# Attention heads: four row-score halves in front of the subtraction of the maxima, and the product with the inverse sums one step earlier

### What does this kernel compute?

```python
space_dot = jnp.einsum('bhqd,bhkd->bhqk', q_hyp, k_hyp)
time_dot = q_time * jnp.swapaxes(k_time, -1, -2)
attn_logits = -(space_dot - time_dot) / math.sqrt(HD)
attn = jax.nn.softmax(attn_logits, axis=-1)
out = jnp.einsum('bhqk,bhkd->bhqd', attn, v_tan)
```

### Which lines change?

On TensorE the third row-score half of a pair moves from between the subtraction of the maxima and the outputs, and the fourth from behind the outputs, to places in front of the subtraction. The turned scores of the second tile are cut into their two halves so that row scores and turned scores alternate. On VectorE `weighted`, the product of the head before with its inverse sums, moves from the step c == 5 into the step c == 4, right behind `inverses`.

```diff
-            def turned_scores(b, hd, c, first=False):
+            def turned_scores(b, hd, c, first=False, halves=(0, 1)):
 
                 if not first:
                     pe.wait_ge(s_exp, b * TILES + hd * TB + c - 1)
-                for u, bank in enumerate(logit_banks(c)):
+                for u in halves:
+                    bank = logit_banks(c)[u]
                     nc.tensor.matmul(bank, qkT[0:KP, H + hd, c * P:(c + 1) * P],
                                      qkT[0:KP, hd, u * HALF:(u + 1) * HALF], start=True, stop=False)
...
+                    row_scores_ahead(b, hd, c, left, 0)
                     turned_scores(b, hd, c, first and c == 0)
-                    row_scores_ahead(b, hd, c, left, 0)
-                    turned_scores(b, hd, c + 1, first and c == 0)
                     row_scores_ahead(b, hd, c, left, 1)
+                    turned_scores(b, hd, c + 1, first and c == 0, (0,))
+                    row_scores_ahead(b, hd, c + 1, left, 0)
+                    turned_scores(b, hd, c + 1, True, (1,))
+                    row_scores_ahead(b, hd, c + 1, left, 1)
                     maxima_subtracted(b, hd, par, c)
-                    row_scores_ahead(b, hd, c + 1, left, 0)
                     for n in (c - 2, c - 1):
                         if c > 0:
                             outputs(b, hd, n)
                         elif not first:
                             outputs(b, hd - 1, TB + n)
-                    row_scores_ahead(b, hd, c + 1, left, 1)
...
                     if c == 4 and not first:
                         inverses(b, hd - 1)
-                    if c == 5 and not first:
                         weighted(b, hd - 1)
```

### Where does the old version spend its time?

One profiled execution on the slowest core, in us unless ns is written; L12 is line 12 of the kernel. 1 busy time (PEld: TensorE's weight loads), 2 busy tenths in 40 slices (PEclk: granted clock), 3 DMA queues, 4 the chain that ended last, 5 costly groups with the idle time before them and its releaser, 6 DMA issues. The chain is left out here.

```text
span 6116.1 us, 94770 instructions
## 1 busy us (share of the span) xinstructions
PE 4902.9 (80%) x27420; PEld 2077.1 (34%) x27420; DVE 4865.0 (80%) x10599; ACT 3748.2 (61%) x5393; POOL 1094.8 (18%) x1593
## 2 busy tenths in 40 slices
PE   6979788797979888795999754428888888888877
PEld 3333333333343333333666522211111111115555
DVE  6767675876767676775888688879999999997878
ACT  5555555555565555553444377768888888885543
POOL 0001000000001000000111100003444444435521
PEclk8989899898989989897999976655555555559989
DMA  0000000000000000001111133341111111115522
GB/s 25 1 8 8 8 8 2 15 1 15 1 8 8 8 8 2 8 1 34 41 41 41 50 100 128 127 138 50 48 51 48 51 50 49 50 44 183 170 88 72
DMA packets 198911, 273.67 MB, mean 45 GB/s; under 512 B 13989, under 2 KB 157989, under 8 KB 192454
## 3 DMA queue, kind: packets, MB, share of 16 engines
q1 hardware_dynamic: 181190, 252.90, 13.3%
q10 hardware_dynamic: 17408, 16.78, 0.8%
HBM read 151.14 MB, written 118.49 MB: 44 GB/s over the span
## 5 line engine op out<-in xcount | busy, mean ns | idle before, releaser
L668 DVE TENSOR_REDUCE at_nmax<-at_ps_t 128x1 f32<-128x512 f32 x2048 | 1352.1, 688 | 464.8 <-PE at_ps_t L347 448.0
L503 ACT ACTIVATE at_probsT<-at_ps_s 128x1024 f32<-128x1024 f32 x1024 | 992.4, 1021 | 629.2 <-PE at_ps_s L379 629.2
L347 PE MATMUL at_ps_t<-at_qkT 108*128 108x512 bf16 x2048 | 830.8, 407 | 29.8 <-DVE at_nmax L668 18.6
L2080 DVE SCALAR_TENSOR_TENSOR sc_decayed<-sc_da,sc_state 128x256 f32<-128x256 f32 x2048 | 775.7, 425 | 8.0 <-ACT sc_da L2035 8.0
L2090 DVE CUSTOM_DVE_ANT_0 sc_state<-sc_xd,sc_decayed 128x256 f32<-128x256 f32 x2048 | 761.1, 413 | 1.3 <-DVE sc_decayed L2080 1.3
L2042 ACT ACTIVATE sc_xd<-sc_ps_du,sc_bt 128x512 f32<-128x512 f32 x1024 | 651.0, 693 | 175.1 <-PE sc_ps_du L1983 175.1
L1948 POOL TENSOR_SCALAR sc_xd<-sc_xd 128x1024 f32<-128x1024 f32 x512 | 533.2, 1041 | 803.7 <-ACT sc_xd L2042 803.7
L1972 PE MATMUL sc_da<-sc_parts,sc_sel 24*128 24x512 bf16 x1024 | 568.1, 609 | 118.4 <-DMA sc_sel<-sc_sel 83.6
L1983 PE MATMUL sc_ps_du<-sc_parts,sc_sel 24*128 24x512 bf16 x1024 | 565.0, 609 | 112.1 <-ACT sc_xd L2042 112.0
L369 PE MATMUL at_ps_s<-at_qkT 108*128 108x512 bf16 x2048 | 618.5, 385 | 15.0 <-ACT at_probsT L503 11.2
L2035 ACT ACTIVATE sc_da<-sc_da,sc_a_col 128x1024 f32<-128x1024 f32 x512 | 563.6, 1101 | 0.4 <-PE sc_da L1972 0.4
(11 more groups left out here) (308 smaller groups left out, 7687.3 us busy)
## 6 DMA issues: line engine op xcount, KB each, us to landing
dt_parts<-si_pt SPq DMA_DIRECT2D x64, 384.0 KB, 2.6
du_parts<-si_pu SPq DMA_DIRECT2D x64, 384.0 KB, 3.2
sc_parts<-dt_parts SPq DMA_DIRECT2D x128, 192.0 KB
sc_parts<-du_parts SPq DMA_DIRECT2D x128, 192.0 KB
u_tok<-si_ut SPq DMA_DIRECT2D x8, 2048.0 KB, 8.4
y<-sc_yo SPq DMA_DIRECT2D x256, 64.0 KB
so_yin<-y SPq DMA_DIRECT2D x32, 512.0 KB
so_uin<-u_tok SPq DMA_DIRECT2D x32, 512.0 KB
```

What stands on the lines that cost most here:

```text
L347: nc.tensor.matmul(ps_t[c][:], qkT[0:KP, hd, t * P:(t + 1) * P], qkT[0:KP, H + hd, c * HALF:(c + 1) * HALF], start=True, stop=True).then_i ...
L503: nc.scalar.activation(probsT[:, c % RING, :], ps_s[c % 2][:], ACT.Exp).then_inc(s_exp, 1)
L668: nc.vector.tensor_reduce(nmax[:, par, c, t:t + 1], ps_t[c][:], AX_X, ALU.max, negate=True).then_inc(s_max, 1)
L2080: nc.vector.scalar_tensor_tensor(decayed[:, ch], da[q % 2][:, j % 2, ch], DECAY_MIN, state[:, (j - 1) % SRING, ch], ALU.max, ALU.mult).the ...
```

### What were the times without the change?

| | |
|---|---|
| time, median of 3 runs | 6119.58 us (6117.58 to 6119.93) |
| the profiled execution | 6117.85 us, span 6116.1 us |
| TensorE matmul, busy | 4902.9 us (80%) |
| VectorE, busy | 4865.0 us (80%) |
| ScalarE, busy | 3748.2 us (61%) |
| row-maximum reductions, line 668 | 2048 of them, 1352.1 us busy, 688 ns each |
| exponentials, line 503 | 1024 of them, 992.4 us busy, 1021 ns each |

### What was predicted before the run?

The prediction took VectorE's reductions, above ScalarE's loop, to bound the ordinary pairs; +0.68 and -0.62 us per head gave +7 us, the fifteenth heads +5 us, together +12 us. Forecast 6134 us, range 6070 to 6185.

### Faster or slower?

The kernel needs nearly the same time, 0.34% less.

| | before | changed |
|---|---|---|
| median | 6119.58 us, 7 runs (6117.58 to 6122.31) | 6098.57 us, 7 runs (6095.39 to 6104.42) |
| ratio | 1 | 0.9966, 95% interval 0.9955 to 0.9978 |
| span of the profiled execution | 6116.1 us | 6093.6 us |
| TensorE, VectorE, ScalarE busy | 4902.9, 4865.0, 3748.2 us | 4957.5, 4857.9, 3736.4 us |
| reductions, exponentials, mean | 688, 1021 ns | 688, 1021 ns |

A forecast was written before the change was run, and what follows sets the result against it.

The forecast's parts named there:

- a chain through VectorE: Ordinary pairs, new order: first reduction after 1.76 us, two reductions 1.35 us, release and last half 0.5 us; 3.62 us.
- the release of the bank and the last row-score half: End of a pair, from the second reduction to the next subtraction of the maxima: some 0.5 us.
- the forecast of +0.06 us per head: One head's four pairs: 0.68 us more in the ordinary pairs, 0.62 us less in the last two.
- The ordinary pairs would grow: A head's two ordinary pairs: fourth half waits for the second reduction, 3.62 us each, 0.34 us more.
- The last two pairs at 3.80 us each: A head's last two pairs: an ordinary pair plus some 0.2 us of transposes each, 0.62 us less together.
- The stall of 1.07 us would go: Turning of the row maxima: its 1.07 us wait for the product with the inverse sums goes.
- The sum over the heads: Eight batches: +7 us over 14 heads each, +5 us for the fifteenth; together +12 us.
- the two loops: Pairs in the new order: ScalarE's loop takes 3.49 us, VectorE's asks for more, 3.62 us.
- The rival: All four pairs: only ScalarE's loop binds, about 3.5 us each, 0.8 us less per head, near 6045 us; no separate chance.

### Why was the prediction wrong?

The main cause of the 21 us: the change takes away one stall, TensorE's 1.07 us wait per head for the product with the inverse sums, and gives nearly all of it back, because the order of the matmuls that it brings makes each of a head's four pairs of key tiles longer: 3.48 to 3.79 us, where the product moved alone leaves 3.27 to 3.49 us. With the product moved alone the kernel took 5987.3 us, 133 us less than before; with the order changed as well it took 6098.6 us. The new order costs 111 us of the 133.

A head has four pairs: two ordinary ones, a third with the turned-back outputs and a last with the turning of the row maxima, which held the stall.

- **The failed step is the size of one term.** For the new order the prediction added up a chain through VectorE: 1.76 us from one subtraction of the maxima to the first reduction, 1.35 us for two reductions, and some 0.5 us for the release of the bank and the last row-score half. No row stood behind the 0.5 us. In the changed kernel this term measured 0.37 to 0.38 us in all four pairs: the half takes 0.32 us, so the release takes 0.05 to 0.06 us where 0.18 us had been allowed. That is 0.48 us per head too much. Other terms took 0.17 us of it back, and the forecast of +0.06 us per head became -0.25 us (14.76 to 14.51 us).
- **The ordinary pairs would grow, because the fourth half waits for the second reduction: right in mechanism, too large in size.** Forecast was 3.62 us; 3.48 and 3.54 us were measured, from 3.27 and 3.28 us. The chain through VectorE gives these lengths term by term: 1.76 + 1.34 + 0.38 and 1.75 + 1.41 + 0.38 us.
- **The last two pairs at 3.80 us each: 3.79 and 3.70 us were measured, the first of them partly by luck.** In the third pair the last term was 0.13 us shorter than forecast, but the first reduction started 2.13 us after the subtraction where 1.76 us and 0.2 us for the transposes had been reckoned; the two errors nearly cancel.
- **The stall of 1.07 us would go: right, but it was booked to the move of the product alone.** In the old order that is so: with the product alone the last pair of a head fell from 4.72 to 3.49 us. But in the changed kernel the new order takes the stall away by itself: with the order changed alone, and the product left where it was, the kernel took 6099.9 us, the time of both together. There the fourth half is reduced earlier, so VectorE comes to the product sooner, and the product ends 0.25 us before TensorE reaches the turning. The prediction did not ask whether each part does the same thing. This does not move its sum, but it hid that one part alone was worth far more.
- **The sum over the heads.** The prediction counted 14 heads of a batch with the stall; the trace before has 104 such waits, 13 in each of eight batches, since the first head has no head before it. These give 104 x -0.25 = -26 us. In one batch of the two traces the first head's pairs, which never had the stall, take 0.36 us longer than before and the fifteenth head 0.13 us; over eight batches that is +4 us. Together -22 us, against the measured -21.0 us. The forecast was a difference of two terms of 0.6 us, so errors of less than 0.1 us in each of four pairs turned its sign.
- **Which of the two loops holds the pairs in the new order.** With each reduction taken over 256 instead of 512 columns in the changed kernel a head fell from 14.51 to 13.86 us; in the old order the same edit left a head at 13.53 us. So of the 0.98 us per head that the new order costs, 0.65 us go when VectorE's reductions are shorter, and the 0.33 us that remain go with ScalarE's loop, which now holds a second row-score half: in that trace the matmuls from its release to the subtraction run without a gap. The two are not spread alike. The ordinary pairs keep most of their growth when the reductions are shorter (3.42 and 3.50 us, against 3.48 and 3.54 us with full ones), so there ScalarE's loop lies close below VectorE's; most of what VectorE adds lies in the last two pairs, 0.29 and 0.26 us. No run shortened ScalarE's loop in the new order.
- **The rival, all four pairs at about 3.5 us if only ScalarE's loop bound, did not come about,** because the reductions bind as well. Its size per head was right: with shorter reductions the pairs took 3.42 to 3.50 us. Its time was added up wrongly; four pairs of 3.5 us give about 6036 us by the prediction's own figures, and not 6045 us.

### What carries over to other kernels?

Before two parts of a change are added up, ask of each whether the other already removes the same wait; run them apart, since here one of them alone was six times as good as both. Where matmuls need a buffer back from another engine, look at where they stand in the loop of the engine that is fed next: here, gathered in front of the point that feeds ScalarE, they lengthened its loop by their own time and waited for their buffers besides; spread over the period, they lost nothing in a head that shorter reductions would give back. Where the forecast is a small difference of two large terms, the release times between engines have to be read from the trace to a few hundredths of a microsecond.

### What did the runs show of the hardware?

- The release from VectorE to a waiting TensorE took about 0.05 us: with shorter reductions two end at 422.86 and the weight load that waited for them starts at 422.91; in the changed kernel the second reduction of a pair ends at 515.50, the weight load starts at 515.55 and its matmul at 515.56.
- A change between full-width matmuls and matmuls of 32 rows came with about 0.1 us on TensorE. Among full-width matmuls of 512 columns the spacing is 0.22 us (510.27 to 510.49); in front of the four 32-row matmuls of the subtraction it is 0.32 us (515.56 to 515.88). The Trainium skill, TensorEngine Tiling (Array Packing), section Key Properties, states that changing the tiling mode drains TensorE; the longer spacing fits that, though no trace here shows the drain itself. The changed kernel has one such change fewer in each pair; how much of that reaches the time no run shows apart from the rest.
